# The first mixture-of-experts layer fetches its rows by an inverse index instead of scattering them

## The chip, the cores and the metric

The kernel runs on one core of a Trainium2 chip. The metric is the device time of one execution in microseconds (us). The engines are PE (matrix), DVE (vector), ACT (activation functions), POOL (general purpose; it also issues every indirect DMA) and SP (issues most plain DMAs).

## The reference

Input `x` is 64 x 32 tokens of 128 channels (2048 tokens). There are two layers, each a conditioning part and a mixture-of-experts part, each added to `x`.

- Layer 0, conditioning: a recurrence over 32 steps, `h = tanh(x_t Wx + b + h Wh)`.
- Layer 0, experts: `shared(h) + sum over the best 3 of 31 experts of gate * (gelu(h W1 + b1) W2 + b2) + h`, all matrices 128 x 128; the shared part has the same form. This is the part that the change touches.
- Layer 1, conditioning: 4 experts and a shared one, hidden width 512, mixed per sample by gates that need the mean of the layer's input over all 32 steps.
- Layer 1, experts: the best 2 of 8 experts, hidden width 512.

## The kernel before

Tokens are kept time-major and are cut into four quarters of 512 (16 blocks of 128). Every engine has its own instruction stream, written out by hand, and semaphores order them; nothing is scheduled by a planner. The order in the code is the order on the engine.

**Layer 0, experts.** The last quarter (number 3) is known last, when the recurrence ends, and is done densely: all 31 experts are computed for its 512 tokens, an *item* for each expert. An item is a first matrix product (`item0` on PE), a gelu on ACT, a product with the gates on DVE (`hg0`, L1278) and a second product (`second0`) that accumulates in PSUM. Items 0 to 3 are the shared expert on the four quarters. The gates come in rows that are broadcast over the partitions (`gates_a`, tile `g0a`).

The first three quarters (1536 tokens, 12 blocks, 3 experts each) are done by routing. DVE computes each token's place among the rows of its expert (`places0`), and POOL sends the rows with 36 indirect DMAs to a table `xd` in memory (`scatter0`, L776: 12 blocks x 3 choices, 128 rows each). SP fills the ends of the tables with zeros (`fill`, L582, 32 DMAs). SP then loads the rows in 33 *tiles* of two halves of 128 rows (`load0`); a half belongs to one expert. The first 31 halves are the first rows of the 31 experts, the other 35 belong to experts with more rows, found at run time (`tables0`). A tile goes through a transpose on PE (`turn0`), a copy on DVE (`x_out`, L1323), a product (`first0`, L1839), a gelu on ACT (L941), a product (`out0`, L1852), a copy on DVE (`y_out`, L1335) and a store to `yd` (`store0`). For the 35 later halves POOL copies the weights (L804).

When all of `yd` is stored, POOL fetches for each token its three results with 36 indirect DMAs (L814, tile `ygat`, quarter after quarter); DVE weights and adds them (`combine`, L1294 and L1296), PE turns them back (`back`, L1879), and DVE adds them to `x_f` (`x1`, L1363).

Around this, 27 of the 35 dense items run ahead of the tiles (`N_A`), and 8 run after them, while POOL fetches.

**Layer 1, conditioning.** 21 *units* (expert, quarter) of four products each, numbered `n`; the first four units are the shared expert in the order of `ORDER = [0, 3, 1, 2]`. Each needs its quarter of `x_f`, split in a high and a low part (ACT L953, DVE L1369). With `n` from 1 to 16 ACT also issues a DMA of 616.5 KB that clears a piece of the next layer's table (L988). The means over all steps (`means`, L1382) come at n = 11, behind `x1` of the last quarter.

**Layer 1, experts.** Rows are scattered, 23 tiles of 256 rows computed and added by indirect DMAs. The change leaves it as it is.

## Time and profile before

| | us |
|---|---|
| median of 3 runs | 466.12 (463.37 to 468.74) |
| profiled execution | 465.75 |
| its span, first to last instruction | 464.0 |
| busy: PE, DVE, ACT, POOL | 365.6, 305.4, 240.7, 217.6 |

```profile
PE   8997979948767982743697999999766999898820
DVE  2687598416745633554764899999886888777722
ACT  2333323405425530723295788877435998887710
POOL 4216777810024477771000015251760688888880
```

These are four lines of the page: the span in 40 equal slices of 11.6 us, each digit the busy share in tenths. Up to about 37 us is the recurrence, 37 to 98 us the dense items beside the scatters, 98 to 162 us the tiles, 162 to 218 us the fetching of results, then the second layer. PE, DVE and ACT are thinly used between slices 14 and 19, where POOL is at 7 tenths.

### The profile page before, as it was taken

The numbers are of one execution on the slowest core, as the hardware profiler recorded it, in microseconds if no ns is written. First come the engines' busy times: TensorE is split into PE (matmuls) and PEld (weight loads), VectorE is DVE, ScalarE is ACT, GpSimd is POOL, SyncE is SP. The second block draws the span as 40 slices with busy tenths as digits, with TensorE's granted clock in tenths as the row PEclk, the third lists the DMA queues.
The fourth block names the chain that finished last, engine by engine and source line by source line (L and its number), as shares of the span: only waits on it lengthen the run. The fifth ranks groups of instructions, "written<-read, shape, count | busy, mean of one in ns | idle before, by whom it ended". The sixth has DMA issues, their size and how long they took to land.

```text
span 464.0 us, 7487 instructions
## 1 busy us (share of the span) xinstructions
PE 365.6 (79%) x2095; PEld 291.8 (63%) x2095; DVE 305.4 (66%) x865; ACT 240.7 (52%) x562; POOL 217.6 (47%) x255
## 2 busy tenths in 40 slices
PE   8997979948767982743697999999766999898820
PEld 7993334428667731622585898878625999888820
DVE  2687598416745633554764899999886888777722
ACT  2333323405425530723295788877435998887710
POOL 4216777810024477771000015251760688888880
PEclk9998999988997996678697999999957999999985
DMA  4772787483876431557262214220128854676526
GB/s 111 189 185 69 233 261 244 148 245 87 228 203 191 115 131 51 186 176 297 109 251 71 56 31 145 73 78 31 48 72 211 224 101 112 166 172 160 120 59 213
DMA packets 70862, 67.90 MB, mean 146 GB/s; under 512 B 11717, under 2 KB 60166, under 8 KB 70054
## 3 DMA queue, kind: packets, MB, share of 16 engines
q1 hardware_dynamic: 57702, 47.13, 33.8%
q0 software_dynamic: 9952, 9.08, 9.8%
q10 hardware_dynamic: 3168, 11.22, 6.1%
q8 instruction: 17, 0.28, 0.2%
q14 instruction: 23, 0.19, 0.1%
HBM read 33.06 MB, written 27.35 MB: 130 GB/s over the span
## 4 chain that ended last, share of the span: by engine, by line
PE 40%; DVE 19%; POOL 15%; issue 13%; DMA 7%; ACT 2%; SPq 2%; POOLq 1%; DVEq 0%; ACTq 0%
POOL xd L776 7%; POOL ygat L814 7%; PE ps L2046 6%; PE ps L1655 6%; PE ps L1657 5%; PE ps L1656 5%; DVE hid_lo L1429 5%; PE ps L1839 2%; PE ps L2048 2%; PE ps L1754 2%; DMA yd<-yr 2%; PE ps L1752 2%; PE ps L1852 2%; DVE c_f L1449 1%; DMA ygat<-yd,idxy 1%
## 5 line engine op out<-in xcount | busy, mean ns | idle before, releaser
L976 ACT ACTIVATE hid<-ps,cols 128x512 f32<-128x512 f32 (+3 forms) x84 | 52.1, 621 | 34.8 <-PE ps L1657 32.2
L1429 DVE TENSOR_TENSOR hid_lo<-hid,hid_hi 128x512 fp32r<-128x512 f32 (+3 forms) x84 | 48.7, 600 | 15.5 <-ACT hid_hi L980 14.6
L832 POOL DMA_INDIRECT disp<-stage,idx x32 | 34.1, 1067 | 43.7 <-DVE idx L1503 35.5
L776 POOL DMA_INDIRECT xd<-stage,idx x36 | 42.4, 1178 | 17.1 <-issue 10.7
L814 POOL DMA_INDIRECT ygat<-yd,idxy x36 | 37.8, 1049 | 16.2 <-issue 10.7
L980 ACT ACTIVATE hid_hi<-ps,cols 128x512 fp32r<-128x512 f32 (+3 forms) x73 | 45.3, 621 | 0.0
L913 ACT ACTIVATE hid<-ps,cols 128x512 f32<-128x512 f32 x35 | 23.9, 687 | 38.5 <-PE ps L1785 26.5
L1796 PE MATMUL ps<-yg,raw 128*128 128x512 f32 x62 | 32.4, 616 | 12.8 <-DVE yg L1278 12.8
L1655 PE MATMUL ps<-in_hi,wc 128*128 128x512 f32 (+3 forms) x84 | 34.3, 408 | 6.1 <-DVE in_lo L1369 6.1
L1785 PE MATMUL ps<-h_f,raw 128*128 128x512 f32 x70 | 36.8, 618 | 0.0
L873 POOL DMA_INDIRECT out_dram<-ysb,xrow_a x16 | 25.9, 1617 | 21.4 <-DVE ysb L1621 16.9
L804 POOL COPY w1d<-raw 128x128 f32 x35 | 11.0, 313 | 49.6 <-ACT hr L941 49.4
L2046 PE MATMUL ps<-wf,hid_hi 128*128 (+1 forms) x128 | 31.7, 339 | 1.7 <-DVE ysb L1621 1.2
L1655 PE MATMUL ps<-hid_hi,wc 128*128 128x512 f32 (+3 forms) x84 | 32.1, 383 | 1.0 <-DVE hid_lo L1429 0.9
L1656 PE MATMUL ps<-in_lo,wc 128*128 128x512 f32 (+3 forms) x84 | 32.2, 384 | 0.0
L1657 PE MATMUL ps<-in_hi,wc 128*128 128x512 f32 (+3 forms) x84 | 32.1, 383 | 0.0
L1656 PE MATMUL ps<-hid_lo,wc 128*128 128x512 f32 (+3 forms) x84 | 31.2, 372 | 0.0
L1657 PE MATMUL ps<-hid_hi,wc 128*128 128x512 f32 (+3 forms) x84 | 31.0, 369 | 0.0
L1059 ACT ACTIVATE hid<-ps,b1d 128x256 f32<-128x256 f32 x60 | 24.9, 472 | 10.0 <-PE ps L1657 6.2
L1796 PEld LDWEIGHTS ps<-yg,raw 128*128 128x128 f32 x62 | 11.3, 194 | 28.6 <-DVE yg L1278 19.1
L2048 PE MATMUL ps<-wf,hid_lo 128*128 (+1 forms) x128 | 28.5, 223 | 0.0
L873 POOL DMA_INDIRECT out_d<-ysb,xrow_a x16 | 25.7, 1607 | 5.8 <-issue 4.5
(294 smaller groups left out, 1069.3 us busy)
## 6 DMA issues: line engine op xcount, KB each, us to landing
disp<-empty ACTq DMA_DIRECT2D x16, 616.5 KB
w1d<-wf SPq DMA_DIRECT2D x15, 512.0 KB
g0a<-gt_d SPq DMA_DIRECT2D x5, 1280.0 KB, 9.0
yd<-yr SPq DMA_DIRECT2D x33, 128.0 KB, 1.9
xrow_a<-disp SPq DMA_DIRECT2D x16, 137.0 KB, 3.3
xd<-zero SPq DMA_DIRECT2D x32, 64.0 KB
g0c<-gt_d SPq DMA_DIRECT2D x4, 512.0 KB, 5.3
rawf_a<-in_L_ffn_w_dram SPq DMA_DIRECT2D x8, 256.0 KB, 2.8
```

The costliest lines, as they stand in the source:

```text
L776: G.indirect_dma_start(out=xd, out_offset=bass.IndirectOffsetOnAxis(ap=idx0[:, i, k:k + 1].bitcast(U32), axis=0), in_=stage0[:, i, :], in_ ...
L814: G.indirect_dma_start(out=ygat[:, i, k, :], out_offset=None, in_=yd, in_offset=bass.IndirectOffsetOnAxis(ap=idxy[:, i, k:k + 1].bitcast(U ...
L873: G.indirect_dma_start(out=(out_rows, out2)[t % 2], out_offset=bass.IndirectOffsetOnAxis(ap=xrow(t)[:, a, D:D + 1].bitcast(U32), axis=0), ...
L976: A.activation(hid[:, n % 4, lo:hi], src, ACT.Gelu_apprx_tanh, bias=bias).then_inc(s_hid, 1)
L980: A.activation(hid_hi[:, n % RING, lo:hi], src, ACT.Gelu_apprx_tanh, bias=bias).then_inc(s_hia, 1)
L1429: V.tensor_tensor(hid_lo[:, n % RING, a:b], hid[:, n % 4, a:b], hid_hi[:, n % RING, a:b].bitcast(F32), ALU.subtract).then_inc(s_lo, 1)
L1655: M.matmul(o, wa, va, start=start, stop=False, skip_group_check=True)
L1656: M.matmul(o, wa, vb, start=False, stop=False, skip_group_check=True)
L1657: return M.matmul(o, wb, va, start=False, stop=stop, skip_group_check=True)
L1796: M.matmul(bank(q), raw2[:, e, :], src, start=False, stop=q < SQ, skip_group_check=True).then_inc(s_y0, 1)
L2046: M.matmul(o[:, 0:2 * P], split_at(t, f, True)[:, s], w, start=f == 0, stop=False, skip_group_check=True)
L2048: op = M.matmul(o[:, 0:P], split_at(t, f, False)[:, s], w[:, 0:P], start=False, stop=f == FC - 1, skip_group_check=True)
```

## The change

Nothing is scattered in layer 0 any more. SP stores the rows of the three routed quarters once, in the order of the tokens, to `hd` (3 DMAs). DVE computes for each token the three rows of the result table that are its own (`rows_of_results`, `results0`, now ahead of the first `hg0`), splits each into the number of the half and the row in it (`halves`), and writes one-hot parts: for each of 36 (block, choice) pairs one of 128 columns that marks the row, and two of 66 columns that mark the half, scaled by the token's partition and by its block (`parts_of`: 3 instructions a pair, 108 in all). PE multiplies and sums the 36 pairs (`tokens_of_rows`); the sum holds for each half and row the number of the token that goes there. DVE makes the index `invx` of it, and POOL fetches the rows of the 66 halves with 66 indirect DMAs out of `hd`, straight into the buffers of the tiles (20 tiles in flight in place of 12). The zero fills, SP's tile loads and POOL's weight copies are gone; the weights of the 35 later halves are copied by 35 DMAs that SP issues between the loads of the gates, and their biases come from a product with a one-hot matrix.

All 35 dense items now run ahead of the tiles (PSUM ring of three banks in place of four). In layer 1, quarter 3 goes first (`ORDER = [3, 0, 1, 2]`), its `x1` runs beside the tiles, and `combine`, `x1` and the splits of quarters 0, 1 and 2 stand at n = 3, 7 and 11, each just before its unit.

```diff
-ORDER = [0, SQ] + list(range(1, SQ))
+NGA = -(-E0 // NG0)
+
+MADE_AT, USED_AT = J0, J0 + 4
+
+WD_AT = {3: (0, LOAD0), 4: (LOAD0, DYN0)}
+WD_A = 26
+
+ORDER = [SQ] + list(range(SQ))
...
-    return (0, SQ)[u] if u < 2 else (u + 1) % 2
+    return u % 2
...
+            return 4 + n % 3
...
+        def brought(eng, t):
+
+            eng.wait_ge(s_rw[t % RW0], 32 * (t // RW0 + 1))
...
+        def back_bank(q):
+
+            return (2, 3, 2, SQ)[q]
...
+            for q in range(SQ):
+                sp.wait_ge(s_st0, q + 1)
+                sp.dma_start(hd.rearrange("(i p) d -> p i d", p=P)[:, 4 * q:4 * q + 4, :],
+                             stage0[:, 4 * q:4 * q + 4, :]).then_inc(s_hd, 16)
...
+                if k == 3:
+                    sp.wait_ge(s_tab, 1)
+                    expert_of0 = (multi(tab0[0:1, 0:LOAD0], mybir.EngineType.SP, E0)
+                                  + multi(tab0[0:1, LOAD0:DYN0], mybir.EngineType.SP, E0))
+                    sp.wait_ge(s_w0, 48)
+                    sp.wait_ge(s_w0b, 48)
+                    sp.wait_ge(s_inv, 1)
+                if k in WD_AT:
+                    for j in range(*WD_AT[k]):
+                        sp.dma_start(wd(j), raw12[:, :, bass.ds(expert_of0[j], 1), :].rearrange("p l e f -> p l (e f)")
+                                     ).then_inc(s_wd[0] if j < LOAD0 else s_wd[1], 16)
...
-            sp.wait_ge(s_z0, J0)
-            sp.wait_ge(s_fill, 16 * (E0 + 1))
-            sp.wait_ge(s_disp, 16 * T0 * K0)
-            for t in range(XR0):
-                load0(t)
...
-            sp.wait_ge(s_hg0, NA)
+
+            sp.wait_ge(s_hg0, E0)
...
-                pool.wait_ge(s_idx, q + 1)
-                pool.wait_ge(s_st0, q + 1)
-                for i in range(4 * q, 4 * q + 4):
-                    for k in range(K0):
-                        G.indirect_dma_start(
-                            out=xd, out_offset=bass.IndirectOffsetOnAxis(ap=idx0[:, i, k:k + 1].bitcast(U32), axis=0),
-                            in_=stage0[:, i, :], in_offset=None, bounds_check=ROWS0 - 1, oob_is_err=False
-                        ).then_inc(s_disp, 16)
...
-            for q in range(SQ):
-                scatter0(q)
             residual(SQ)
 
...
-            for j in range(DYN0):
-
-                t = (E0 + j) // 2
-                if j >= W0:
-                    pool.wait_ge(s_m1, t - 1)
-                    pool.wait_ge(s_thi, t - 1)
-                G.tensor_copy(w1d0[:, j % W0, :], raw1[:, bass.ds(expert_of0[j], 1), :].rearrange("p e f -> p (e f)")
-                              ).then_inc(s_w1d0, 1)
-                G.tensor_copy(b1d0[:, j % W0:j % W0 + 1], cols[:, bass.ds(expert_of0[j], 1)]).then_inc(s_w1d0, 1)
...
+            pool.wait_ge(s_hd, 16 * SQ)
+            pool.wait_ge(s_inv, 1)
+            for h in range(NH0):
+                t = h // 2
+                if t >= RW0 and h % 2 == 0:
+                    brought(pool, t - RW0)
+                if t >= XR0 and h % 2 == 0:
+                    pool.wait_ge(s_tr, t - XR0 + 1)
+                G.indirect_dma_start(
+                    out=xr0(t)[:, h % 2, :], out_offset=None, in_=hd,
+                    in_offset=bass.IndirectOffsetOnAxis(ap=invx[:, h:h + 1].bitcast(U32), axis=0),
+                    bounds_check=N_TOK0 - 1, oob_is_err=False).then_inc(s_rw[t % RW0], 16)
...
+                if t == 2:
+                    x1_hi(0)
...
-                    if n in (5, 11):
-                        x1_hi(2 if n == 5 else 3)
+                    if n in (3, 7, 11):
+                        x1_hi((n + 1) // 4)
...
+                    link(V.tensor_tensor(u_cmp[:], upto0[:], u_m[:].unsqueeze(1).broadcast_to([P, E0, E0]),
+                                         ALU.mult))
+                    link(V.tensor_reduce(u_end[:], u_cmp[:], AX, ALU.add))
...
+                    link(V.tensor_tensor(u_past[:], cf[:, 0:DYN0].unsqueeze(2).broadcast_to([P, DYN0, E0]),
+                                         u_end[:].unsqueeze(1).broadcast_to([P, DYN0, E0]), ALU.is_ge))
...
+                results = tops[:, :, 0:K0]
+                link(V.tensor_scalar(half_v[:], results, -(TR + 1) / 2, 1.0 / TR, ALU.add, ALU.mult))
+                link(V.tensor_scalar(half_v[:], half_v[:], WHOLE, None, ALU.add))
+                link(V.tensor_scalar(half_v[:], half_v[:], -WHOLE, None, ALU.add))
+                link(V.scalar_tensor_tensor(row_v[:], half_v[:], -float(TR), results, ALU.mult, ALU.add))
+
+            def parts_of(i):
+
+                for k in range(K0):
+                    n = K0 * i + k
+                    V.tensor_scalar(in_row[:, n, :], row_no[:], row_v[:, i, k:k + 1], None, ALU.is_equal)
+                    V.tensor_scalar(in_half[:, n, 0, :], half_no[:], half_v[:, i, k:k + 1], part_no[:, 0:1],
+                                    ALU.is_equal, ALU.mult)
+                    V.tensor_scalar(in_half[:, n, 1, :], half_no[:], half_v[:, i, k:k + 1], float(i),
+                                    ALU.is_equal, ALU.mult).then_inc(s_oh, 1)
+
+            def tokens_of_rows():
+
+                dve.wait_ge(s_invp, 1)
+                link(V.tensor_copy(in_tile[:], ps[:, 7, 0:NH0]))
+                V.scalar_tensor_tensor(invx[:], ps[:, 7, NH0:2 * NH0], float(P), in_tile[:], ALU.mult,
+                                       ALU.add).then_inc(s_inv, 1)
...
+            tables0(0)
+            tables0(1)
...
-            for n in range(N_A):
-                if n >= J0:
-                    hg0(n)
-                if n < 7:
-                    tables0(n)
-                elif n < 11:
-                    rows_of_results(n - 7)
-                elif n == 11:
-                    results0()
-                elif n < 12 + SQ:
-                    shared_out(n - 12)
+            for part in range(4):
+                rows_of_results(part)
+            results0()
+            halves()
+            for n in range(J0, N_ITEMS0):
+                hg0(n)
+                k = n - MADE_AT
+                if k < T0 // 2:
+                    parts_of(2 * k)
+                    parts_of(2 * k + 1)
+                elif k == T0 // 2:
+                    tables0(2)
+                elif k == T0 // 2 + 1:
+                    tables0(3)
+                    tokens_of_rows()
+                elif k == T0 // 2 + 4:
+                    later_biases()
+                elif k - T0 // 2 - 5 in range(SQ):
+                    shared_out(k - T0 // 2 - 5)
...
+                if t == 1:
+                    x1(0)
+                if t == 4:
+                    x1_lo(0)
...
-                    if n in (3, 4):
-                        combine(1, n - 3)
-                    if n == 5:
-                        x1(2)
-                        x1_lo(2)
-                    if n == 8:
-                        combine(2, 0)
-                        combine(2, 1)
+                    if n in (3, 7, 11):
+                        k = (n + 1) // 4
+                        combine(k - 1, 0)
+                        combine(k - 1, 1)
+                        x1(k)
+                        x1_lo(k)
...
+            def tokens_of_rows(k):
+
+                pe.wait_ge(s_oh, K0 * (2 * k + 2))
+                if k == 0:
+                    pe.wait_ge(s_run, SQ)
+                for n in range(2 * k * K0, (2 * k + 2) * K0):
+                    op = M.matmul(ps[:, 7, 0:2 * NH0], in_row[:, n, :], in_half[:, n, :, :].rearrange("p a b -> p (a b)"),
+                                  start=n == 0, stop=n == T0 * K0 - 1, skip_group_check=True)
+                if k == T0 // 2 - 1:
+                    op.then_inc(s_invp, 1)
...
-            for n in range(N_A, N_ITEMS0):
-                item0(n)
-                if n >= N_A + LAG0:
-                    second0(n - LAG0)
-            for n in range(N_ITEMS0 - LAG0, N_ITEMS0):
-                second0(n)
-            back(0)
```

POOL, from the end of the recurrence to the results. `stage` holds the routed rows, `xr_a` to `xr_c` are the buffers of the tiles. Before:

```order
L783 TENSOR_TENSOR x_f<-x_f,h_f 128x512 x3
L776 DMA xd<-stage_81,idx_154 51712x128 x36
L783 TENSOR_TENSOR x_f<-x_f,h_f 128x512
L493 TENSOR_LOAD tab_165 x2
L804 ISA
L804 COPY w1d_87<-raw_60 128x128
L806 ISA
L806 COPY b1d_167<-cols 128x1
```

With the change:

```order
L778 TENSOR_TENSOR x_f<-x_f,h_f 128x512 x4
L795 DMA xr_a<-hd,invx 128x128 x12
L795 DMA xr_b<-hd,invx 128x128 x12
L795 DMA xr_c<-hd,invx 128x128 x16
L795 DMA xr_a<-hd,invx 128x128 x12
L795 DMA xr_b<-hd,invx 128x128 x12
L795 DMA xr_c<-hd,invx 128x128 x2
L806 DMA ygat<-yd,idxy 128x128 x36
```

36 scatters that needed `idx`, ready block by block, became 66 fetches that all need `invx`; the 36 fetches of results still stand behind them.

DVE with the change, around the index; `yg` is the product with the gates (`hg0`), and six groups of one such product and 18 one-hot instructions stand ahead of these rows:

```order
L1213 TENSOR_SCALAR in_row<-row_no,row_v 128x128
L1214 TENSOR_SCALAR in_half<-half_no,half_v,part_no 128x66
L1216 TENSOR_SCALAR in_half<-half_no,half_v 128x66
L1264 TENSOR_TENSOR yg_73<-hid_72,g0a 128x512
L1168 TENSOR_TENSOR u_past<-cf,u_end 128x1085
L1170 TENSOR_REDUCE u_e<-u_past 128x35
L1264 TENSOR_TENSOR yg_73<-hid_72,g0a 128x512
L1172 TENSOR_SCALAR u_e<-u_e 128x35
L1173 CAST tab_172<-u_e 1x35
L1174 TENSOR_SCALAR u_one<-u_e,part_no 32x35
L1222 COPY in_tile<-ps 128x66
L1223 SCALAR_TENSOR_TENSOR invx<-ps,in_tile 128x66
```

The last row is the one that POOL waits for. It stands behind eight `yg` products, 108 one-hot instructions and the table of later experts.

## Rows read from the trace of the kernel before

**Rows 1.** The page's chain that ended last: shares of the span by engine

```profile
PE 40%; DVE 19%; POOL 15%; issue 13%; DMA 7%; ACT 2%; SPq 2%; POOLq 1%; DVEq 0%; ACTq 0%
```

**Rows 2.** Timeline of POOL, scatters: start us, length us, engine, line, operation [idle before, releaser]

```profile
37.45 1.23 POOL L776 DMA_INDIRECT xd<-stage,idx  x1 [6.46 <-ACT h_f L896]
...
46.77 0.98 POOL L776 DMA_INDIRECT xd<-stage,idx  x1 [0.30 <-issue]
...
77.30 1.42 POOL L776 DMA_INDIRECT xd<-stage,idx  x1 [0.30 <-issue]
...
82.25 1.41 POOL L776 DMA_INDIRECT xd<-stage,idx  x1 [0.30 <-issue]
...
89.12 1.41 POOL L776 DMA_INDIRECT xd<-stage,idx  x1 [0.30 <-issue]
```

**Rows 3.** Timeline of DVE in the dense items

```profile
47.22 0.68 DVE L1139 COPY gates_T<-ps 32x512 f32<-32x512 f32 x1 [3.58 <-PE ps L1700]
...
56.44 0.69 DVE L1278 TENSOR_TENSOR yg<-hid,g0a 128x512 f32<-128x512 f32 x1 [3.72 <-DMA g0a<-gt_d]
...
57.05 1.27 DVE L1197 TENSOR_TENSOR u_past<-cf,u_end 1x1085 f32<-1x1085 f32 x1
...
71.60 1.20 DVE L1235 MAX8 tops<-sloty 128x8 f32<-128x31 f32 x12
...
82.12 0.69 DVE L1278 TENSOR_TENSOR yg<-hid,g0a 128x512 f32<-128x512 f32 x1 [1.02 <-PE ps L1796]
...
88.98 0.69 DVE L1278 TENSOR_TENSOR yg<-hid,g0a 128x512 f32<-128x512 f32 x1 [1.02 <-PE ps L1796]
```

**Rows 4.** Timeline of DVE: three small single-source instructions in a row

```profile
232.36 0.50 DVE L1391 TENSOR_SCALAR agg<-agg_t 128x128 f32<-128x128 f32 x3
```

**Rows 5.** DMA issues (KB each, median us to landing), and SP's issues of fills

```profile
g0a<-gt_d SPq DMA_DIRECT2D x5, 1280.0 KB, 9.0
...
ygat<-yd,idxy POOLq DMA_INDIRECT x36, 2.6
...
50.55 16.41 SPq L582 DMA_DIRECT2D xd<-zero  x25
```

**Rows 6.** Timelines of PE, ACT and DVE in the tiles

```profile
103.55 1.19 PE L1839 MATMUL ps<-xs,raw 128*128 128x128 f32 x4 [5.84 <-issue]
...
104.53 0.64 PE L1823 MATMUL ps<-ident,xr_a 128*128 128x128 f32 x2
...
107.52 1.00 PE L1852 MATMUL ps<-raw,hr 128*128 128x128 f32 x4
...
106.06 0.62 ACT L941 ACTIVATE hr<-ps,cols 128x128 f32<-128x128 f32 x2 [0.66 <-PE ps L1839]
...
105.21 0.42 DVE L1323 COPY xs<-ps 128x256 f32<-128x256 f32 x1 [9.61 <-PE ps L1823]
...
159.84 0.42 DVE L1335 COPY yr<-ps 128x256 f32<-128x256 f32 x1 [0.55 <-PE ps L1852]
```

**Rows 7.** Timeline of POOL: first and last of the 36 result fetches

```profile
162.92 1.08 POOL L814 DMA_INDIRECT ygat<-yd,idxy  x1 [5.54 <-DMA yd<-yr]
...
210.36 1.00 POOL L814 DMA_INDIRECT ygat<-yd,idxy  x1 [0.30 <-issue]
```

**Rows 8.** Timelines of DVE and PE behind the last result fetch

```profile
217.31 0.48 DVE L1294 TENSOR_SCALAR ygat<-ygat,g 128x128 f32<-128x128 f32 x2 [5.87 <-DMA ygat<-yd,idxy]
...
220.70 1.29 DVE L1429 TENSOR_TENSOR hid_lo<-hid,hid_hi 128x512 fp32r<-128x512 f32 x2
...
225.72 0.68 DVE L1363 TENSOR_TENSOR x_f<-x_f,ps 128x512 f32<-128x512 f32 x1
...
220.84 1.11 PE L1879 MATMUL ps<-ident,ygat 128*128 128x128 f32 x4 [8.46 <-DVE ygat L1296]
```

**Rows 9.** Timeline of ACT's queue: first and last of six table-clearing DMAs

```profile
206.52 0.91 ACTq L988 DMA_DIRECT2D disp<-empty  x2
...
211.74 0.37 ACTq L988 DMA_DIRECT2D disp<-empty  x1
```

More of the change, by code:

```diff
@@ L62 @@
 NT0 = NH0 // 2
-ROWS0 = E0 * STR0 + TR
-W0 = 4
 LOAD0 = 18
-XR0 = 12
+XR0 = 20
+RW0 = 5
+WHOLE = 12582912.0
 WC_AT = list(range(3, 33, 3))
@@ L379, in build @@
         s_away = sem("s_away")
+        s_hd = sem("s_hd")
+        s_rw = [sem(f"s_rw{k}") for k in range(RW0)]
+        s_oh = sem("s_oh")
+        s_invp = sem("s_invp")
+        s_inv = sem("s_inv")
+        s_one = sem("s_one")
+        s_b1 = sem("s_b1")
+        s_wd = [sem(f"s_wd{k}") for k in range(2)]
         s_condp = sem("s_condp")
@@ L601, in _ @@
             gates_a(1)
-            for e in range(6, E0):
-                fill(e)
             for k in range(2, NGA):
@@ L953, in x1_hi @@
                 A.activation(in_hi[:, cut], x_f[:, cut], ACT.Copy).then_inc(s_x1hi, 1)
-            x1_hi(0)
-            x1_hi(1)
+            for t in range(NT0):
+                act.wait_ge(s_m1, t + 1)
+                if t >= 3:
+                    act.wait_ge(s_ty, t - 2)
+                if 2 * t + 1 >= E0:
+                    act.wait_ge(s_b1, 1)
+                for a in range(2):
+                    h = 2 * t + a
+                    bias = cols[:, R_B0 + 1 + h:R_B0 + 2 + h] if h < E0 else b1d0[:, h - E0:h - E0 + 1]
+                    op = A.activation(hr[:, t % 3, a * TR:(a + 1) * TR], bank(6 + t % 2)[:, a * TR:(a + 1) * TR],
+                                      ACT.Gelu, bias=bias)
+                op.then_inc(s_thi, 1)
+                if t == 2:
+                    x1_hi(0)
+                if t in WC_AT:
+                    wc_high(WC_AT.index(t))
             def tokens_out(g):
@@ L1336, in y_out, with x1, x1_lo @@
                               ).then_inc(s_yo, 1)
+            def x1(k):
+                q = ORDER[k]
+                cut = slice(q * C0, (q + 1) * C0)
+                dve.wait_ge(s_res, 4)
+                if q < SQ:
+                    dve.wait_ge(s_back, q + 1)
+                else:
+                    dve.wait_ge(s_y0, N_ITEMS0)
+                V.tensor_tensor(x_f[:, cut], x_f[:, cut], bank(back_bank(q)), ALU.add).then_inc(s_x1, 1)
+            def x1_lo(k):
+                q = ORDER[k]
+                cut = slice(q * C0, (q + 1) * C0)
+                dve.wait_ge(s_x1hi, k + 1)
+                V.tensor_tensor(in_lo[:, cut], x_f[:, cut], in_hi[:, cut].bitcast(F32), ALU.subtract).then_inc(s_x1lo, 1)
             dve.wait_ge(s_gd, 16)
@@ L1805, in open0, with later_biases @@
                          skip_group_check=True)
-            for n in range(N_A):
+            def tokens_of_rows(k):
[7 more added lines that the diff above has]
+                    op.then_inc(s_invp, 1)
+            def later_biases():
+                pe.wait_ge(s_one, 1)
+                pe.wait_ge(s_inv, 1)
+                M.matmul(ps[:, 7, 256:256 + DYN0], rows[0:N0, :], u_one[:], start=True, stop=True).then_inc(s_invp, 1)
+            for n in range(N_ITEMS0):
                 item0(n)
```

294 lines of the change are left out of this document (90 added, 204 removed).

## The prediction

> **What bounds the kernel now.** I read the chain of waits first, then the timeline of each engine on it. The shares of the chain [rows 1] show POOL with 15% of the span, and "issue" with 13%, in which the 0.30 us between POOL's DMA instructions lie. In the scatters' timeline [rows 2] the reader is to see two pitches: the undisturbed instruction takes 0.98 us, and one can start every 1.28 to 1.31 us; beside the dense items it takes 1.41 us and the seven intervals from 77.30 to 89.12 us average 1.69 us. DVE's timeline [rows 3] says why: in that stretch its product with the gates repeats every 1.715 us (82.12 to 88.98 in four steps), PE's pace for an item, and the fetch at 82.25 starts 0.13 us into one. A scatter beside a DVE copy out of PSUM (46.77 beside 47.22) keeps 0.98 us. So POOL's DMA instruction that starts within a DVE instruction with two operands in SBUF waits for its end. Then the results: 36 fetches that start from 162.92 to 210.36 us [rows 7], pitch 47.44/35 = 1.355 us. Before that, tiles run from 103.55 to 160.26 us [rows 6].
>
> **What it removes.** The scatters, fills, tile loads and weight copies. The scatters stand on today's way to the tiles, so what counts is when the tiles are fed and end. The eight dense items behind the tiles ran beside the result fetches, which bound that stretch: moving them gains nothing by itself.
>
> **Term 1, the index.** Nothing can be fetched before `invx`. DVE's gates copy at 47.22 [rows 3] stays about there: two parts of the table move ahead of it, into the 3.58 us in which DVE was idle; places0 is about 1 us shorter. Then come the rows of the results (about 5 us), which end before the first gates land. Today the first product with gates is at 56.44, waiting for their DMA, which competes with 25 fills that are gone; I take 55. Then six groups of one product (0.61 us to the next instruction) and 18 one-hot instructions. No row is a bf16 one-hot; the nearest is three single-source instructions of 128 elements in 0.50 us [rows 4], 0.14 us apart, and 12 MAX8 of 31 elements in 1.20 us [rows 3], 0.10 apart. With 6 of the first and 12 of the second kind, 2.04 us: a group is 2.65 us, six are 15.9 us, and PE (1.716 us an item) no longer sets the pace. Then a product and two instructions of 1.27 us (one is in [rows 3], the reduction behind it is of its size), 3.2 us, and a product, five small ones and the last two, 1.5 us. PE's 36 small products end while DVE is at the table. Index at 55 + 15.9 + 3.2 + 1.5 = 75.6 us. Lower end: all at 0.10, gates at 54: 73. Upper end: all at the whole 0.22 us that such an instruction lasts, 87.
>
> The Trainium skill, "VectorE: DVE Perf Modes", section "The perf-mode tier table", gives bf16 `tensor_scalar` twice the fp32 rate; by it, as an estimate, a group would be some 0.5 us shorter and the index 3 us earlier. No row here shows an all-bf16 one.
>
> **Term 2, the fetches.** 66 on one queue. DVE has 23 products left after the index, PE-bound at 1.716 us: 22 x 1.716 = 37.8 us. A fetch that misses a product comes 0.4 us earlier relative to the next, which lasts 0.69 us, so the two lock: 22 fetches at 1.716. The other 44 run beside the tiles, where DVE mostly copies from PSUM: 44 x 1.31 = 57.6 us, and 17 two-operand instructions (splits of weights, gate weights), each hit about half the time for half its length, 2.4 us. The last fetch starts at 75.6 + 37.8 + 60.0 - 1.3 = 172.1 us. Ends: 1.31 throughout, 8.9 + 2.4 us less; 1.48, the scatters' mean over all 35 intervals from 37.45 to 89.12, beside the tiles too, 5 us more.
>
> **Term 3, from there to the result fetches.** Landing 2.6 us, the median of result fetches [rows 5]. One tile from end to end, by the slow rows at its start [rows 6]: transposes 0.64, copy 0.42, products 1.19, gelus 0.62, products 1.00, copy 0.42, together 4.3 us. Store to first result fetch: 160.26 to 162.92, 2.7 us. First result fetch at 181.7 us against 162.92: **+18.8 us**.
>
> **What hides behind it.** SP now issues 35 register-addressed DMAs between the gates' loads. Such fills took 16.41/25 = 0.66 us each [rows 5]; 18 take 12 us, so the fifth load of gates goes out near 92 us, lands 9.0 us later [rows 5], near 101, and is wanted near 96. Dense items end near 118 in place of 113. The tiles, at their average today (56.7/33 = 1.72 us), then end at 118 + 57 = 175, under the 179 (172.1 + 2.6 + 4.3) that the fetches set: 4 us of cover. If the cover goes, each 0.1 us more a tile costs 3.3 us. The stop of the tiles for weights (loads behind t = 12) has the same cover, since 20 tiles may be in flight.
>
> **Term 4, behind the last result fetch.** Its distance from the first stays. Today it is issued at 210.36 and DVE's combine starts at 217.31 [rows 7, 8], 6.95 us later, with six clearing DMAs of 616.5 KB issued from 206.52 to 211.74 [rows 9]. With the new order four stand there; between none and the whole 6.95 - 2.6 = 4.35 us I take 2. Today the sum for quarter 2 is at 225.72, 8.4 us after 217.31, since three items of work stand between. Now combine (3.39), transposes (1.11) and hand-offs stand alone, 4.7 us: 3.7 us gained. Together **-5.7 us**. The means, the later units and the second layer follow as before.
>
> Sum: +18.8 - 5.7 = +13.1 us on the profiled execution's 465.75: **479 us**. That execution is 0.4 us under the median of 466.12, far less than the sum's own uncertainty.
>
> **Rivals.**
> A. *The fetches do not lock.* The Trainium skill, "SBUF — State Buffer", section "Who interferes with whom", says that a two-input `tensor_tensor` takes only the read side of the shared ports and was seen not to stall descriptor writing. As a mechanism here: DVE never holds a fetch, every one has a pitch of 1.31 us, and the index comes at its lower end, 73. Then the last starts at 73 + 65 x 1.31 = 158.2, the first result fetch at 167.8, +4.9; with the whole of term 4 (-8.0) the time is 463 us, with half of it 467: not slower. It decides from an index before 75 and a dense stretch under 1.4 us a fetch. For it: the scatters' mean pitch over all of their stretch, 1.48, shows that most of them were held little. Against it: the 1.41 us of rows 2, which is why I don't forecast it. Chance 0.2.
> B. *One-hot instructions cost their full length.* Index at 87, everything later by 11.5 us: 490 us. For it: two carry two per-partition scalars, and no row shows such an instruction. Chance 0.12.
> C. *Tiles become the bound*, by late gates and SP's queue (the price above): two loads late and tiles at 1.9 us, 485 us. Against it: today's 1.72 us contains waits for loads that are gone. Chance 0.08.
> The forecast, POOL bound from the index to the last result fetch: 0.6.
>
> **Range and chances.** Within the forecast the unknown ends give 470 to 486. Adding most of B and C above and half of A below gives 467 to 489. About 1% (4.7 us) is what a measurement can tell from no change: 461.5 to 470.8. Faster by more needs A with more than its whole gain: 0.07. Within 1%: most of A and the foot of the forecast, 0.17. Slower: 0.76.
>
> **What would show it.** Index written near 75.6 us; groups of 2.65 us on DVE. 66 POOL instructions at 1.7 us up to about 115 us and near 1.35 after; from about 140 us on, PE's transposes waiting for the fetches' DMA. First result fetch near 182, last near 229; the sum for quarter 2 about 9.7 us after that in place of 15.4. It is wrong if the tiles end long before or after 179, if POOL waits anywhere among the 66 (for a landing or a buffer), or if the first layer's delay does not reach the end.

## The result and the profile after

The changed kernel takes **498.09 us** (median of 10 runs, 494.3 to 501.67) against 464.73 us before (median of 10, 462.93 to 468.74): ratio 1.071, 95% interval 1.067 to 1.076. The prediction had the direction and missed the size: it said 479 us, with a range of 467 to 489. The profiled execution took 499.35 us, 33.6 more than that of before. Ratios, here and below, compare the fast executions alone, while medians are of all, because some executions of one kernel run a few per cent slower than the rest.

The page of the changed kernel first; the chain of before is in [rows 1].

```profile
span 497.6 us, 7370 instructions
PE 45%; DVE 23%; DMA 10%; issue 8%; SPq 8%; POOL 2%; ACT 2%; DVEq 0%; POOLq 0%; ACTq 0%
PE ps L1641 7%; PE ps L1643 6%; PE ps L1642 6%; SPq L635 5%; PE ps L2034 5%; DMA yd<-yr 3%; DVE hid_lo L1419 3%; DMA g0a<-gt_d 3%; PE ps L1841 3%; PE ps L1853 2%; PE ps L2036 2%; PE ps L1740 2%; PE ps L1779 2%; DVE in_half L1214 2%; DMA out_dram<-ysb,xrow_b 2%
```

POOL, 15% of the chain before, has 2%. In its place stand SP's queue (L635, the weight copies), the gate loads and the stores of results. The forecast had the first two behind a cover of 4 us and only rival C put them on the path; the stores were on no path of it.

The timeline of POOL, both kinds of fetches (L795 fetches rows, L806 results; start, duration, line, idle time before with its releaser):

```profile
83.09 1.37 POOL L795 DMA_INDIRECT xr_a<-hd,invx  x1 [45.58 <-DVE invx L1223]
...
171.67 0.99 POOL L795 DMA_INDIRECT xr_c<-hd,invx  x1 [0.30 <-issue]
204.17 1.07 POOL L806 DMA_INDIRECT ygat<-yd,idxy  x1 [31.51 <-DMA yd<-yr]
...
249.95 1.00 POOL L806 DMA_INDIRECT ygat<-yd,idxy  x1 [0.30 <-issue]
```

The last of the 66 fetches starts at 171.67 us, where 172.1 was forecast. Then POOL idles for 31.5 us, where the forecast had 9, until the last results are stored. That gap is most of the error.

DVE's timeline: the one-hot groups, the table, the index, the two stops for gates (L1264), the stop of the tiles (L1329), and the end of quarter 2:

```profile
55.14 0.69 DVE L1264 TENSOR_TENSOR yg<-hid,g0a 128x512 f32<-128x512 f32 x1 [2.99 <-DMA g0a<-gt_d]
55.75 0.25 DVE L1213 TENSOR_SCALAR in_row<-row_no,row_v 128x128 bf16<-128x128 bf16 x1
55.91 0.30 DVE L1214 TENSOR_SCALAR in_half<-half_no,half_v,part_no 128x66 bf16<-128x66 bf16 x1
56.12 0.24 DVE L1216 TENSOR_SCALAR in_half<-half_no,half_v 128x66 bf16<-128x66 bf16 x1
56.27 0.25 DVE L1213 TENSOR_SCALAR in_row<-row_no,row_v 128x128 bf16<-128x128 bf16 x1
...
58.85 0.68 DVE L1264 TENSOR_TENSOR yg<-hid,g0a 128x512 f32<-128x512 f32 x1
...
77.96 1.27 DVE L1168 TENSOR_TENSOR u_past<-cf,u_end 128x1085 f32<-128x1085 f32 x1
79.27 1.28 DVE L1170 TENSOR_REDUCE u_e<-u_past 128x35 f32<-128x1085 f32 x1
81.89 0.23 DVE L1223 SCALAR_TENSOR_TENSOR invx<-ps,in_tile 128x66 int32<-128x66 f32 x1
...
112.89 1.90 DVE L1264 TENSOR_TENSOR yg<-hid,g0a 128x512 f32<-128x512 f32 x3 [13.62 <-DMA g0a<-gt_d]
...
128.27 1.90 DVE L1264 TENSOR_TENSOR yg<-hid,g0a 128x512 f32<-128x512 f32 x3 [8.78 <-DMA g0a<-gt_d]
...
181.75 0.42 DVE L1329 COPY yr<-ps 128x256 f32<-128x256 f32 x1 [15.37 <-DMA yd<-yr]
...
255.83 0.47 DVE L1280 TENSOR_SCALAR ygat<-ygat,g 128x128 f32<-128x128 f32 x2
...
260.57 0.69 DVE L1340 TENSOR_TENSOR x_f<-x_f,ps 128x512 f32<-128x512 f32 x1 [1.28 <-PE ps L1876]
```

The idle 13.62 and 8.78 us are gates that arrive late. SP's queue says why:

```profile
89.07 13.96 SPq L635 DMA_DIRECT2D wd_a<-raw  x18
103.07 0.61 SPq L614 DMA_DIRECT2D g0a<-gt_d  x1
103.82 8.19 SPq L635 DMA_DIRECT2D wd_a<-raw  x8
112.15 7.60 SPq L635 DMA_DIRECT2D wd_b<-raw  x9
119.79 1.08 SPq L614 DMA_DIRECT2D g0a<-gt_d  x2
...
162.54 5.49 SPq L652 DMA_DIRECT2D rawc<-in_L_cond_ew_dram  x4
168.07 32.12 SPq L640 DMA_DIRECT2D yd<-yr  x20
```

18 copies take 13.96 us (0.78 each), and the fifth gate load stands behind them; 17 more hold the sixth. So the dense items end near 139 us and not 118. The third stop is the store of tile 13, as I read the ring of four store buffers: it stands in SP's queue behind five weight loads (L652, 6.0 us), is issued at 168.07, and its landing is waited for until 181.75. The DMA queues of that stretch come with the experiment on it.

### The profile page after: what moved, and what is told of

The parts are those of the page before. It is cut to its first block, busy times and chain, and to the rows that moved or that the text cites. A ratio compares the mean times of both kernels' runs of the same rounds, so it can differ in the third digit from the quotient of the medians.

```text
span 497.6 us, 7370 instructions
## 1 busy us (share of the span) xinstructions
PE 371.5 (75%) x2133; PEld 293.7 (59%) x2133; DVE 316.6 (64%) x953; ACT 241.1 (48%) x562; POOL 230.1 (46%) x221
## 4 chain that ended last, share of the span: by engine, by line
PE 45%; DVE 23%; DMA 10%; issue 8%; SPq 8%; POOL 2%; ACT 2%; DVEq 0%; POOLq 0%; ACTq 0%
PE ps L1641 7%; PE ps L1643 6%; PE ps L1642 6%; SPq L635 5%; PE ps L2034 5%; DMA yd<-yr 3%; DVE hid_lo L1419 3%; DMA g0a<-gt_d 3%; PE ps L1841 3%; PE ps L1853 2%; PE ps L2036 2%; PE ps L1740 2%; PE ps L1779 2%; DVE in_half L1214 2%; DMA out_dram<-ysb,xrow_b 2%
## 5 line engine op out<-in xcount | busy, mean ns | idle before, releaser
L905 ACT ACTIVATE hid<-ps,cols 128x512 f32<-128x512 f32 x35 | 24.0, 687 | 70.5 <-DVE yg L1264 35.8
L806 POOL DMA_INDIRECT ygat<-yd,idxy x36 | 36.1, 1003 | 42.2 <-DMA yd<-yr 31.5
L795 POOL DMA_INDIRECT xr_a<-hd,invx x24 | 26.1, 1089 | 52.6 <-DVE invx L1223 45.6
L1779 PE MATMUL ps<-yg,raw 128*128 128x512 f32 x62 | 35.6, 663 | 15.2 <-DVE yg L1264 14.8
L1264 DVE TENSOR_TENSOR yg<-hid,g0a 128x512 f32<-128x512 f32 x31 | 20.8, 687 | 38.2 <-DMA g0a<-gt_d 25.4
L1768 PE MATMUL ps<-h_f,raw 128*128 128x512 f32 x70 | 39.2, 647 | 0.0
L1641 PE MATMUL ps<-in_hi,wc 128*128 128x512 f32 (+3 forms) x84 | 33.6, 400 | 7.0 <-DVE in_lo L1346 7.0
L1641 PE MATMUL ps<-hid_hi,wc 128*128 128x512 f32 (+3 forms) x84 | 32.7, 389 | 1.0 <-DVE hid_lo L1419 0.9
L1642 PE MATMUL ps<-in_lo,wc 128*128 128x512 f32 (+3 forms) x84 | 31.9, 380 | 0.0
L1643 PE MATMUL ps<-in_hi,wc 128*128 128x512 f32 (+3 forms) x84 | 31.9, 380 | 0.0
L1643 PE MATMUL ps<-hid_hi,wc 128*128 128x512 f32 (+3 forms) x84 | 31.6, 377 | 0.0
L1329 DVE COPY yr<-ps 128x256 f32<-128x256 f32 x33 | 14.0, 423 | 23.4 <-DMA yd<-yr 15.4
## 6 DMA issues: line engine op xcount, KB each, us to landing
disp<-empty ACTq DMA_DIRECT2D x16, 616.5 KB, 3.7
```

The lines of the kernel that those rows point to most:

```text
L806: G.indirect_dma_start(out=ygat[:, i, k, :], out_offset=None, in_=yd, in_offset=bass.IndirectOffsetOnAxis(ap=idxy[:, i, k:k + 1].bitcast(U ...
L1641: M.matmul(o, wa, va, start=start, stop=False, skip_group_check=True)
L1642: M.matmul(o, wa, vb, start=False, stop=False, skip_group_check=True)
L1643: return M.matmul(o, wb, va, start=False, stop=stop, skip_group_check=True)
L1768: M.matmul(bank(z_bank(n)), raw1[:, e, :], h_f[:, cut], start=True, stop=True).then_inc(s_z0, 1)
L1779: M.matmul(bank(q), raw2[:, e, :], src, start=False, stop=q < SQ, skip_group_check=True).then_inc(s_y0, 1)
```

## The experiments

All ratios are to the kernel before, measured in the same set. There were three sets, in which the median of the kernel before was 464.05, 467.22 and 464.69 us, so medians of different sets can be told apart only beyond about 3 us. The first set has a_gates, a_spread, a_both and b_term4, the second a_table, a_row0, a_direct and b_both, the third the others, on another chip. A table at the end of this section compares the traces without that spread.

Theory Q: SP's queue makes the gates late. Theory D: empty entries of the index are all 0, so many fetches read one row, which is slow. From the reference's inputs I count 4608 filled entries of 8448; halves 55 to 65 are all empty.

**a_gates: gate loads not behind many copies.** `copy_in(j)` is the DMA of L635.

```diff
-WD_AT = {3: (0, LOAD0), 4: (LOAD0, DYN0)}
+WD_AT = {3: (0, 4), 4: (4, 12), 5: (12, 20), 6: (20, 28)}
                 store0(t)
+                if t < 7:
+                    copy_in(28 + t)
```

> The changed kernel, but SP's 35 weight copies are spread: 4, 8, 8, 8 behind the gate loads 4 to 7 and seven among the first stores of the tiles, so that no gate load waits long. Theory Q (SP's queue is what the prediction missed: the gates' fifth and sixth loads were issued 14 and 9 us late): the two stops of DVE's product (13.6 and 8.8 us) go, dense items end near 118 to 120 us in place of 139.6, the tiles become bound by the fetches, the first result fetch starts near 185 us in place of 204.2, time about 479 us. Theory R (the slow packets of the fetches' queue near the end bound the tiles whatever came before): dense items end near 119 too, but the last tiles still stop for loads and stores up to about 10 us, time about 488 us. If neither matters, 498 us.

Measured: 485.66 us, ratio 1.047 (1.040 to 1.054). The stops for gates shrink from 22.4 to 7.3 us, the tiles' transposes start at 117.1 instead of 136.5. The granted clock of PE shows what a stop costs beside its own length. The windows of the changed kernel and then of this one (busy us of PE, PEld, DVE, ACT, POOL, then PEclk, DMA share, GB/s):

```profile
100.00:110.00 10.00, 4.45 (x11) 1.71 (x9) 0.00 (x0) 1.40 (x3) 7.56 (x9) 0.89 0.86 239
110.00:120.00 10.00, 6.36 (x10) 2.80 (x11) 3.28 (x5) 1.82 (x3) 7.86 (x8) 0.60 1.00 251
```

```profile
100.00:110.00 10.00, 10.00 (x25) 4.43 (x24) 3.28 (x5) 3.93 (x6) 7.76 (x8) 1.00 1.03 329
110.00:120.00 10.00, 10.00 (x27) 4.49 (x26) 4.64 (x8) 2.94 (x5) 7.96 (x7) 1.00 1.00 272
```

In the changed kernel PE is idle for 5.5 us of the first window; the granted clock of the next is 0.60 of 2.4 GHz, so mostly the lower level of 1.2 GHz, and 10 matmuls are busy for 6.36 us. In a_gates PE stays busy, the granted clock is 1.00, and 27 take 10.00 us. But the first result fetch starts at 190.28 us, 17.5 after the last fetch of rows (172.75), where the forecast has 9.6: that is theory R's case, and its 488 us is nearer than 479. Q holds, and something else bounds the end of the tiles.

**a_spread: an empty entry points to a row of its own.** `no_pad` holds p + 128c + 1; filled entries carry p + 1.

```diff
+                link(V.scalar_tensor_tensor(pad_v[:], in_tile[:], 0.0, no_pad[:], ALU.is_equal, ALU.mult))
+                link(V.scalar_tensor_tensor(in_tile[:], in_tile[:], -1.0, pad_v[:], ALU.add, ALU.add))
```

> The changed kernel, but an entry of the index that no token fills points to a row of its own (row p + 128 c) and not to row 0, so that no 128 fetches read the same 512 bytes. DVE has two more instructions before the index, 0.4 us. Theory D (many descriptors that read one row make slow packets, 0.53 us each at 165 to 175 us, and these hold the loads and stores that share the DMA engines): the packets of the fetches' queue stay near 0.16 us each to the end, the stop of 15.4 us at 181.8 us shrinks to about 6 as in the kernel before, time about 489 us. Theory C (mere contention between fetches, weight loads and stores, whatever the rows): no change, 498 us.

Measured: 484.03 us, ratio 1.044 (1.035 to 1.052). The line of the fetches' queue in the DMA view of 165 to 175 us (packets, MB, share of 16 engines), first in the changed kernel, then in this one:

```profile
q0 software_dynamic: 154, 0.32, 51.5%
```

```profile
q0 software_dynamic: 288, 0.59, 19.5%
```

A packet is 2 KB, four rows. It took 0.515 x 160 us / 154 = 0.54 us (16 engines in 10 us have 160), and takes 0.195 x 160 / 288 = 0.11 us when the rows differ. The stores issued in that stretch land in 13.1 us before the edit and in 2.4 with it (medians):

```profile
yd<-yr SPq DMA_DIRECT2D x3, 128.0 KB, 13.1
```

```profile
yd<-yr SPq DMA_DIRECT2D x7, 128.0 KB, 2.4
```

The stop of 15.4 us is 3.9. The gain is larger than D's 9 us, though the stops for gates are still there (20.1 us).

**a_row0: the suspected cost made as large as it can be.** a_gates with the gathering left out: all entries are 0. The line of the same queue is that of 145 to 155 us.

> The kernel with the gate loads ahead of the weight copies, but all 66 x 128 entries of the index are 0, so every fetch reads row 0 (it leaves the gathering of rows out). Theory D (many descriptors that read one row are slow: 166 packets in 10 us at 86.5% of 16 engines at the end of that kernel, 0.83 us each, 32 packets a fetch): each fetch needs 32 x 0.83 / 16 = 1.7 us of all engines, more than POOL's pitch, so POOL waits for landings among the 66, the last lands near 200 us, time 495 to 505 us. Theory C (contention whatever the rows): as with the gate loads alone, 485.7 us.

```profile
q0 software_dynamic: 174, 0.36, 86.4%
```

Measured: 534.36 us (one run), 49 above a_gates; a packet took 0.864 x 160 / 174 = 0.79 us (in a_gates, at 165 to 175 us, 0.83). The last fetch starts at 199.74 instead of 172.75. I expected 495 to 505, having reckoned the fetches alone; the other transfers wait with them too. DVE stops for gates for 53.9 us in all, and one load of gates takes 28.0 us from issue to landing. The first result fetch is 50.0 us later than in a_gates, which is the whole difference. D is shown, and theory C of a_spread's expectation has fallen.

**a_both: both edits.**

> Both edits together. If theories Q and D both hold, POOL is the bound from the index to the last result fetch: last fetch of rows starts near 175 us, first result fetch near 184, time about 478 us, little under the first edit alone, since the stop has cover once the fetches bound the tiles. If the edits only add up, 498 - 19 - 9 = 470 us.

Measured: 485.33 us, ratio 1.047 (1.038 to 1.056): no better than either alone, and 12.8 us under the changed kernel. I expected about 478. So a_gates and a_spread each bring back nearly all that both bring together. Now POOL is the bound as forecast. Its last fetch of rows starts at 178.50 and the first result fetch at 188.84 us, 10.3 later (forecast 9.6); with one edit the last fetch came at 171.9 or 172.8, but with 17 us behind it. The profiled execution reached the first product 3.3 us late, at 58.44 us, for a reason that lies in the recurrence (see the table below). The rest of the 6 us is term 2's lock, which needs dense items that don't stop: 1.55 us a fetch over the first 21 intervals. POOL's and then DVE's timeline of this kernel:

```profile
104.00 1.42 POOL L807 DMA_INDIRECT xr_b<-hd,invx  x1 [0.30 <-issue]
105.72 1.41 POOL L807 DMA_INDIRECT xr_b<-hd,invx  x1 [0.30 <-issue]
```

```profile
103.85 0.69 DVE L1278 TENSOR_TENSOR yg<-hid,g0a 128x512 f32<-128x512 f32 x1 [1.03 <-PE ps L1793]
105.57 0.69 DVE L1278 TENSOR_TENSOR yg<-hid,g0a 128x512 f32<-128x512 f32 x1 [1.02 <-PE ps L1793]
```

Each fetch starts 0.15 us into a product and lasts 1.41 us. Thirteen do so in a row, at 1.716 us.

**a_table: the index 2.6 us sooner.** `tokens_of_rows()` stands one product sooner, and `tables0(2)` and `tables0(3)` one and two products behind it.

> The kernel with both edits (gate loads ahead of the weight copies, rows of their own for empty entries), and the table of the weight copies (two instructions of 1.28 us and five small ones on DVE) moved behind the index, which comes 2.6 us sooner. Forecast's theory (with both edits POOL bounds from the index to the last result fetch): every fetch and the end come 2.6 us sooner: 482.5 us against 485.3. Rival (the tiles or the tail bound): no change, 485.3 us.

Measured: 482.02 us (four executions: 478.42, 478.46, 485.57, 487.45), ratio 1.030 (1.018 to 1.043). That is 3.3 us less, as the forecast's theory has it, but the intervals overlap and the sets differ, so the time alone does not show it. In the trace the first fetch starts at 80.14, the last at 170.66, and the first result fetch 10.1 us behind it. Counted from the last step of the recurrence, the index comes 3.5 us sooner than in a_both and the end 4.1.

**a_single: the product reads one operand.** The gates are left out of the dense items.

```diff
-V.tensor_tensor(yg0[:, n % 3, :], hid0[:, n % 3, :], dense_gate(n), ALU.mult).then_inc(s_hg0, 1)
+V.tensor_scalar(yg0[:, n % 3, :], hid0[:, n % 3, :], 1.0, None, ALU.mult).then_inc(s_hg0, 1)
```

> The kernel a_table, but DVE's product with the gates (two operands in SBUF, 0.69 us) is a tensor_scalar by 1.0 with one operand in SBUF; it leaves the gates out of the dense items. Theory of term 2 (a DMA instruction of POOL that starts within a DVE instruction with two SBUF operands waits for its end): beside the dense items every fetch has 1.00 us and a pitch of 1.31 us, none of 1.41, and the last starts at 80.1 + 0.7 + 65 x 1.31 = 166 us in place of 170.7; time 4 to 5 us less. Rival (any DVE instruction that writes SBUF holds it, or the hold comes from somewhere else): fetches of 1.1 to 1.4 us stay beside the dense items, last fetch at 169 to 171.

POOL's timeline:

```profile
103.93 0.99 POOL L807 DMA_INDIRECT xr_b<-hd,invx  x1 [0.30 <-issue]
...
110.44 1.22 POOL L807 DMA_INDIRECT xr_b<-hd,invx  x1 [0.31 <-issue]
```

Of the 66 fetches 3 last over 1.3 us, against 12 in a_table. The first 21 intervals take 29.0 us instead of 31.9, the whole 87.2 instead of 90.5. So the lock comes from the product. The run does not show that it comes from the product's second operand, because the edit also shortened the product from 0.69 to 0.43 us, and the fetch at 110.44 is held too. It starts within the one-operand product of DVE's timeline:

```profile
110.36 0.43 DVE L1278 TENSOR_SCALAR yg<-hid 128x512 f32<-128x512 f32 x1 [1.29 <-PE ps L1794]
```

What was left of the product was 0.35 us, and the fetch is 0.22 longer than 1.00. In a_both 0.54 us was left and the fetch is 0.41 longer. Both times that is what was left, less 0.13 us. By these rows a product of 0.43 us can add at most 0.3 us (an estimate), and to stay in step with a product every 1.716 us a fetch must be 0.41 longer: it cannot lock. Two more pairs of rows of a_both, a fetch within a one-operand cast in SBUF, and a fetch within a product that reads PSUM (POOL, DVE; POOL, DVE):

```profile
190.45 1.19 POOL L818 DMA_INDIRECT ygat<-yd,idxy  x1 [0.30 <-issue]
190.35 0.42 DVE L1429 CAST hid_hi<-hid 128x512 fp32r<-128x512 f32 x1
...
93.96 0.99 POOL L807 DMA_INDIRECT xr_a<-hd,invx  x1 [0.30 <-DMA xr_a<-hd,invx]
93.80 0.68 DVE L1285 TENSOR_TENSOR x_f<-x_f,ps 128x512 f32<-128x512 f32 x1
```

The cast holds the fetch and the product with an operand in PSUM does not, although 0.52 us of it was left. Nor does a reduction in SBUF (0.45 us left, the fetch takes 1.00 in a_both). So what holds a fetch in these traces is an fp32 product, sum or cast whose inputs all lie in SBUF, with one operand or two. The Trainium skill, "SBUF — State Buffer", section "Who interferes with whom", says that a DVE instruction with two SBUF inputs contends with a GpSimd instruction that reads SBUF, which agrees. That section of the Trainium skill also remarks that `tensor_tensor` was not seen to stall descriptor work, which does not hold here (1.41 us in place of 1.00).

The time is 478.24 us (one run), about that of the faster two of a_table's four. But this execution wrote its index late, at 84.37 us (a_table's at 78.93). From there to the end it takes 392.1 us against 397.8; 3.7 of these 5.7 us lie between the first fetch and the first result fetch.

**a_direct and a_direct2: ten fetches fewer.** `FETCHED` is 28 tiles; for the last five, which are empty with these inputs, SP loads rows 0 to 127. The diff is from a_direct2:

```diff
-            for h in range(NH0):
+            for h in range(2 * FETCHED):
+                if FETCHED <= t + 10 < NT0:
+                    sp.wait_ge(s_tr, t + 10 - XR0 + 1)
+                    for a in range(2):
+                        sp.dma_start(xr0(t + 10)[:, a, :], hd[0:TR, :]).then_inc(DIRECT[t + 10 - FETCHED][0], 16)
```

> The kernel a_table, and the last ten halves of rows (56 to 65, which hold no token with these inputs) are not fetched by the index: SP loads rows 0 to 127 in their place with ten plain DMAs, five tiles ahead. It leaves out what the general case needs. Theory that POOL's queue is the bound: ten fetches of 1.31 us less, the first result fetch starts 13 us sooner, unless the tiles then bound (they end near 118 to 122 + 57 = 177 us, against 186 now), in which case 9 to 10 us sooner: 470 to 473 us. Rival (POOL has slack): 482.5 us.

Measured: 493.62 us, ratio 1.054 (1.046 to 1.062), where 470 to 473 was expected. My edit made a loop. It has 5 in place of 10, so the load for tile t + 5 stood behind the store of tile t, which PE reaches behind the turn of tile t + 4, and SP's loads went out every 4.95 us.

> As a_direct, but SP issues the plain loads for the last five tiles ten tiles ahead and waits for the buffer alone. In a_direct they were issued five tiles ahead behind a store that itself needs the tile four further on, so each of the last tiles waited for a load issued one tile before (4.95 us a tile). Theory that POOL's queue is the bound between index and result fetches: ten fetches of 1.31 us less, unless the tiles bind first: the first result fetch starts 9 to 13 us sooner than in a_table (180.8), 470 to 473 us. Rival (POOL has slack): 482 us.

Measured: 472.66 us, ratio 1.016 (1.010 to 1.022). That is 9.4 under a_table's median, but a_table was measured in the set whose kernel before was 2.5 us slower, and its median lies between executions 7 us apart. The traces give less. From first fetch to first result fetch it is 95.4 us against 100.7, so 5.2 us less, and from the recurrence to the end 6.5 us less. The expectation had 9 to 13 us. The gap behind the last fetch of rows (162.19) is 16.7 us: the tiles are the bound.

**b_term4: term 4 alone, on the kernel before.**

```diff
-                    if n == 8:
-                        combine(2, 0)
-                        combine(2, 1)
                     if n == 11:
+                        combine(2, 0)
+                        combine(2, 1)
                         x1(3)
```

with `back(2)` one item later on PE.

> The kernel before, with one part of the change alone: quarter 2's results are combined and turned directly ahead of their unit (behind item 11) and no longer behind item 8. Term 4 says that the sum for quarter 2 comes 3.7 us sooner behind the last result fetch (combine 3.4 and transposes 1.1 alone stand between, and items 9 to 11 run while the results land): 461 us. Rival: the items only change places with the combine, and the sum for quarter 2 stays at 15.4 us behind the last result fetch: 464.7 us, no change.

Measured: 461.62 us, ratio 0.996 (0.992 to 0.999). The sum for quarter 2 comes 11.2 us behind the last result fetch instead of 15.4, so 4.2 us sooner, where term 4 has 3.7.

**b_clears and b_both: ACT's clearing DMAs at items 12 to 27, alone and with b_term4.**

```diff
+CLEAR = 12
-                    if 1 <= n <= N_PIECE:
+                    if CLEAR <= n < CLEAR + N_PIECE:
```

> The kernel before with the 16 clearing DMAs moved alone. With both edits the combine started 2.6 us behind the last result fetch in place of 6.95 and the time was 1.9% under the kernel before; with the combine moved alone 0.4%. Theory that the parts add: 461 to 462 us (combine 4.3 us sooner, but the quarter's sum still behind items 9 to 11). Rival (the clears alone carry nothing, since items 9 to 11 take the time): 464 to 465 us.

> The kernel before with quarter 2's combine directly ahead of its unit, and ACT's 16 clearing DMAs of 616.5 KB moved from items 1 to 16 to items 12 to 27 of the second layer, behind the last result fetch. Theory (the clears hold the landing of the last result fetches: 6.95 us from the last issue to the combine, where a fetch alone lands in 2.6): the combine starts up to 4 us sooner, 458 us. Rival (the clears only move, and hold the stores and loads that come later, or the landing is not what the combine waits for): 461.6 us as with the combine alone, or up to 2 us more.

Measured: b_clears 461.26 us, ratio 0.990 (0.986 to 0.994); b_both **459.87 us**, ratio **0.981** (0.973 to 0.989). Both are faster than either kernel. The 1.9% leans on a set in which the kernel before was at its slowest; against its medians in the other measurements, 464.05 to 464.73, it would be 1%. The table below counts 7.6 us. POOL's last fetch and DVE's timeline of b_both:

```profile
215.59 1.00 POOL L815 DMA_INDIRECT ygat<-yd,idxy  x1 [0.30 <-issue]
```

```profile
218.16 0.48 DVE L1295 TENSOR_SCALAR ygat<-ygat,g 128x128 f32<-128x128 f32 x2 [1.18 <-DMA ygat<-yd,idxy]
...
222.91 0.69 DVE L1364 TENSOR_TENSOR x_f<-x_f,ps 128x512 f32<-128x512 f32 x1 [1.28 <-PE ps L1879]
```

From the last fetch to the combine it is 2.6 us, where [rows 7, 8] have 6.95, and to the sum 7.3 in place of 15.4. b_clears alone has the same 2.6 us to the combine (from 212.58 to 215.17) and 11.0 to the sum. So the clears held the landing.

**a_clears: the same on a_table.**

> The kernel a_table with the 16 clearing DMAs at items 12 to 27. In the changed kernel the sum for quarter 2 stands 10.6 us behind the last result fetch; without clears under way the landing takes 2.6 us, so it comes to about 7.5 us: 3 us less than a_table, 479 us. Rival (the clears then hold loads and stores of the second layer): 482 us.

Measured: 479.16 us, ratio 1.029 (1.022 to 1.036). a_table's ratio is 1.030, so no gain is shown; the 2.9 us between the medians is about what the two sets differ by. The trace agrees that little came of it: the sum stands 9.8 us behind the last result fetch, where 7.5 was expected and a_table has 10.8. DVE is busy with items 8 to 11 and starts the combine 5.1 us behind that fetch.

**The traces without their different starts.** The 32 steps of the recurrence are the same code in all kernels, but they do not take the same time in every execution. ACT's timeline, steps 3 and 4 in the changed kernel, then in a_both:

```profile
8.97 0.32 ACT L888 ACTIVATE h_f<-ps,rb_c 128x64 f32<-128x64 f32 x1 [0.53 <-PE ps L1738]
9.81 0.31 ACT L888 ACTIVATE h_f<-ps,rb_c 128x64 f32<-128x64 f32 x1 [0.53 <-PE ps L1738]
```

```profile
10.93 0.31 ACT L900 ACTIVATE h_f<-ps,rb_c 128x64 f32<-128x64 f32 x1 [1.29 <-PE ps L1752]
12.53 0.31 ACT L900 ACTIVATE h_f<-ps,rb_c 128x64 f32<-128x64 f32 x1 [1.29 <-PE ps L1752]
```

A step takes 0.84 us in the one and 1.60 in the other, up to about 14 us. The last step starts at 35.7 to 36.4 us in seven profiled executions, at 38.2 in b_clears and at 39.4 to 39.8 in six, a_both and b_both among them. The cause of that is not shown. The table takes it off; each row is one execution.

| | last step starts | span | from there to the end |
|---|---|---|---|
| before | 36.2 | 464.0 | 427.8 |
| b_term4 | 36.4 | 459.8 | 423.4 |
| b_clears | 38.2 | 462.1 | 423.9 |
| b_both | 39.8 | 460.0 | 420.2 |
| the changed kernel | 35.9 | 497.6 | 461.7 |
| a_gates | 35.7 | 483.6 | 447.9 |
| a_spread | 35.8 | 481.7 | 445.9 |
| a_both | 39.5 | 484.1 | 444.6 |
| a_table | 36.2 | 476.7 | 440.5 |
| a_clears | 39.5 | 478.9 | 439.4 |
| a_direct2 | 39.6 | 473.6 | 434.0 |

By it, the late gates that a_spread keeps cost 1.3 us alone, the slow packets that a_gates keeps 3.3 us, and the two together 17.1. b_term4 gains 4.4 us, b_clears 3.9 and b_both 7.6, so these two nearly add up. a_clears gains 1.1 us on a_table. With one execution a row, a difference of about 1 us shows nothing by itself.

## Why the prediction was wrong

**Term 1** was 6.5 us short: the index is written at 82.1 us, where the forecast had 75.6. The first product was right (55.14 for 55). A group took 3.70 us, not 2.65: the one-hots follow each other at 0.16, 0.21 (the one with two per-partition scalars) and 0.15 us, where my nearest rows had 0.10 and 0.14. That is 6 x 1.05 = 6.3 us. Rival B (0.22 us each) was too dear, the forecast too cheap. The prediction's side estimate, a group 0.5 us shorter than 2.65, pointed the wrong way.

**Term 2** gave 172.1, and 171.67 came, by two errors that cancel: a later index, and a pitch of 1.363 us over all 66, since the dense items whose products hold the fetches stood still for 22 us. a_both, where they don't, shows the mechanism; there all 66 average 1.41 us, where I had (172.1 - 75.6)/65 = 1.48, because the lock sets in only at the eleventh fetch. What holds a fetch is more than I wrote: a one-operand product or cast in SBUF does it too (a_single and a_both). And the scatter at 46.77 in [rows 2] shows nothing of copies out of PSUM, since it began 0.45 us before the copy. a_both's fetch at 93.96 shows that a product with an operand in PSUM does not hold one.

**Term 3** (9.6 us from the last fetch of rows to the first result fetch) holds where POOL bounds: it is 10.3 and 10.1 us in a_both and a_table. **Term 4** was nearly right: the sum stands 10.6 us behind the last result fetch (forecast 9.7), so 4.7 us are gained for 5.7.

**The step that failed** is "What hides behind it", the 4 us of cover. It had four errors.

- The fifth load of gates went out at 103.07 us and not near 92. The fourth load ended at 83.66 and the first copy came 5.4 us later, at 89.07; the code has SP's register loads there, which I had not counted. The 18 copies took 0.78 us each, where I took 0.66.
- I priced one late load (5 us) and not the second block of 17 copies, at 0.93 us each, which makes the sixth load late as well.
- I put the clock behind each stop at nothing (0.60 in the window after the first). The dense items ended some 20 us later than forecast.
- I gave the tiles' stop the same cover. It grew from 6.0 us to 15.4, since the fetches' packets were slow, which no row of before could show and of which I had not thought.

Together they put the first result fetch 22.5 us behind the forecast. Either alone moves the bound from POOL to the tiles (a gap of 17 us behind the last fetch of rows), at a price of 3.3 us or less in the table; the two together cost 12.8 us by the medians. The late gates are rival C's mechanism, which I gave 0.08 and priced at 485. The slow packets are in no rival.

**The account.** With both causes taken away the time is 485.3 us, and the forecast of 479 with term 1 as measured gives 485.5. That they agree to 0.2 us is luck. In a_both's execution the recurrence ended about 3.5 us late and the 66 fetches took 91.6 us instead of 96.5, two errors of opposite sign; from the recurrence to the end it took 444.6 us, where the forecast with term 1 as measured has 447.4. The other 12.8 us of 498.1 are the two causes. Rival A (the fetches do not lock) fell with a_both's lock. Even with a_table's and a_clears' edits the gather stays 2.9% behind: 66 fetches can't start before the index at about 80 us, and take 90 us.

## What to carry to other kernels

Before DMAs are put into a queue ahead of loads that something waits for, write down that queue's order with the measured issue time of each, and ask when every later load goes out, not only the next. An index with empty entries should point each of them to another row, or skip them; never all to one. Two delays behind one cover do not add up: here each alone cost 3.3 us or less and both together 13, so take each away alone and then both. When a difference of a few microseconds matters, count it in the trace from an event that the edit cannot move, since the executions here left the recurrence up to 4.1 us apart.

## What the runs showed of the hardware

- Fetches that read one 512-byte row over and over take 0.54 to 0.83 us for a packet of 2 KB, against 0.11 us with different rows (changed kernel, a_row0 and a_gates against a_spread), and other queues' transfers wait with them (stores 13.1 us against 2.4).
- An indirect DMA instruction of POOL, 1.00 us by itself, is longer when it starts within an fp32 product or cast of DVE whose inputs all lie in SBUF, one or two of them. The rows shown give what is left of that instruction, less 0.13 us (1.41 and 1.19 us in a_both, 1.22 in a_single). A product with an operand in PSUM (0.99 us) and a reduction (1.00) did not hold it.
- A register-addressed copy costs SP's queue 0.73 to 1.1 us, by groups of 4 to 18 of them (changed kernel, a_gates, a_both).
- DMAs of 616.5 KB under way put off the landing of small fetches by 4.4 us (6.95 us before, 2.6 in b_clears and b_both).
- A bf16 `tensor_scalar` of 66 elements with two per-partition scalars takes 0.21 us from one to the next, and 0.15 with one.
- The same step of the recurrence takes 0.84 us in some executions and 1.60 in others, up to about 14 us after the start.
